# Half of some row maxima taken as differences on ScalarE, and value products in two pieces

**Profile.** How to read it: one execution, slowest core, us unless ns; L and a number is a source line. 1 busy time by engine, 2 the same in 40 slices (tenths; PEclk the granted TensorE clock), 3 DMA queues, 4 the chain that set the end, 5 groups by cost and what they waited for, 6 DMA issues and landing times.

```text
span 490.6 us, 6925 instructions; the slowest of 8 cores (484.9 to 490.6 us)
## 1 busy us (share of the span) xinstructions
PE 420.1 (86%) x2588; PEld 197.7 (40%) x2588; DVE 345.9 (71%) x675; ACT 264.7 (54%) x470; POOL 154.6 (32%) x156
## 2 busy tenths in 40 slices
PE   1696789967577897989899898898888999999997
PEld 1356638446333211212122122123254665566656
DVE  5853657547686898999999999986475873344435
ACT  2674174536354205888988988997824423322240
POOL 2997728980414000100000000054032223222330
PEclk9998979979558755999999999999999999999999
DMA  7993000001001243000000000000000000000002
GB/s 207 261 273 82 0 1 2 0 0 44 1 0 33 53 99 75 2 25 23 1 24 3 23 24 0 24 2 2 1 0 1 1 0 1 0 3 1 0 1 86
DMA packets 16595, 16.92 MB, mean 34 GB/s; under 512 B 2865, under 2 KB 15026, under 8 KB 16562
## 3 DMA queue, kind: packets, MB, share of 16 engines
q1 hardware_dynamic: 16394, 16.37, 12.3%
q10 hardware_dynamic: 168, 0.11, 0.1%
HBM read 12.16 MB, written 1.05 MB: 27 GB/s over the span
## 4 chain that ended last, share of the span: by engine, by line
DVE 37%; PE 35%; ACT 7%; DMA 6%; POOL 5%; SPq 4%; issue 4%; ACTq 0%; DVEq 0%; POOLq 0%
DVE row_max L1653 26%; PE bank L1059 25%; DMA q_stack<-in_L_ffn_Wu_dram 4%; ACT r L1001 4%; SPq L565 3%; DVE r L1450 2%; PE bank L1307 2%; DVE r L1571 2%; PE bank L1295 1%; PE bank L1233 1%; PE bank L1317 1%; POOL k_stack L767 1%; PE bank L1073 1%; POOL rstd L727 1%; POOL x_tok L762 1%
## 5 line engine op out<-in xcount | busy, mean ns | idle before, releaser
L1653 DVE TENSOR_REDUCE row_max<-bank 128x1 f32<-128x512 f32 x256 | 154.7, 680 | 3.8 <-PE bank L1233 3.8
L1001 ACT ACTIVATE r<-bank 128x512 f32<-128x512 f32 x256 | 131.3, 606 | 18.6 <-PE bank L1295 18.5
L1233 PE MATMUL bank<-k_stack,q_stack 64*128 64x512 f16 x256 | 89.4, 421 | 4.7 <-issue 2.4
L1295 PE MATMUL bank<-q_stack,k_stack 64*128 64x512 f16 x256 | 75.4, 389 | 16.5 <-ACT r L1001 7.2
L1307 PE MATMUL bank<-r 128*32 128x512 f32 x512 | 69.1, 612 | 2.3 <-ACT r L1001 1.3
L820 POOL TENSOR_TENSOR r<-r 128x512 f16<-128x512 f32 x32 | 37.5, 1174 | 77.3 <-ACT r L1021 77.3
L1014 ACT ACTIVATE r<-bank 128x512 f32<-128x512 f32 x32 | 19.0, 597 | 75.7 <-PE bank L1059 75.6
L1295 PEld LDWEIGHTS bank<-q_stack,k_stack 64*128 64x128 f16 x256 | 18.1, 94 | 92.9 <-ACT r L1001 74.9
L1722 DVE TENSOR_TENSOR r<-r,bank 128x512 f32<-128x512 f32 x32 | 21.8, 685 | 44.8 <-PE bank L1059 43.5
L1059 PE MATMUL bank<-xT,wg_hi 128*128 128x512 f16 x128 | 43.3, 379 | 1.4 <-DVE xT L1470 1.1
L1059 PE MATMUL bank<-xT,wu_hi 128*128 128x512 f16 x128 | 43.3, 379 | 0.0
(11 more groups left out here) (224 smaller groups left out, 706.3 us busy)
## 6 DMA issues: line engine op xcount, KB each, us to landing
k_stack<-in_L_ffn_Wg_dram SPq DMA_DIRECT2D x1, 2048.0 KB, 12.6
q_stack<-in_L_ffn_Wu_dram SPq DMA_DIRECT2D x1, 2048.0 KB, 21.4
q_stack<-r SPq DMA_DIRECT2D x18, 64.0 KB, 2.3
k_stack<-r SPq DMA_DIRECT2D x18, 64.0 KB, 2.2
x_tok<-in_L_attn_x_dram SPq DMA_DIRECT2D x4, 256.0 KB, 4.1
wd_hi<-in_L_attn_w_dram SPq DMA_DIRECT2D x1, 1024.0 KB, 10.8
wd_lo<-in_L_attn_w_dram SPq DMA_DIRECT2D x1, 1024.0 KB, 13.4
r<-in_L_ffn_Wd_dram SPq DMA_DIRECT2D x4, 256.0 KB, 2.8
```

The costliest lines, as they stand in the source:

```text
L1001: act.activation(probs[:, tile % P_SLOTS, :], col_bank((exp_done, tile + 1))[:], ACT.Exp, scale=SCALE).then_inc(exp_done, 1)
L1233: pe.matmul(bank[row_bank_of(n)][:], qs[rows, g, hh % PH, it * P:(it + 1) * P], ks[rows, g, hh % PH, jb * NB:(jb + 1) * NB], start=True, s ...
L1295: pe.matmul(col_bank((exp_done, tile + 1))[:], ks[rows, g, hh % PH, jt * P:(jt + 1) * P], qs[rows, g, hh % PH, ib * NB:(ib + 1) * NB], sta ...
L1653: dve.tensor_reduce(row_max[:, u % 2, it, hh, jb:jb + 1], bank[row_bank_of(n)][:], AX_X, ALU.max)\
```

**Timings so far.**

- time, median of 3 runs: 492.4 us
- profiled execution: 492.37 us
- its span on the slowest core: 490.6 us
- TensorE busy: 420.1 us, 86%
- VectorE busy: 345.9 us, 71%
- ScalarE busy: 264.7 us, 54%
- GpSimd busy: 154.6 us, 32%
- row maxima (L1653), 256: 154.7 us busy
- share of L1653 in the chain that ended last: 26%

**Reference program.**

```python
x = x + _L0_attn_ref(_layernorm(x, axis=-1), ...)
x = x + _L0_ffn_ref(_layernorm(x, axis=-1), ...)
x = x + _L1_attn_ref(_layernorm(x, axis=-1), ...)
x = x + _L1_ffn_ref(_layernorm(x, axis=-1), ...)

def _L1_attn_ref(x, Wq, bq, Wl, bl, Wk, bk, Wv, bv, Wo, bo):
    ...
    q = (x @ Wq + bq).reshape(B, S, H, Dh)
    latent = x @ Wl + bl
    k = (latent @ Wk + bk).reshape(B, S, H, Dh)
    v = (latent @ Wv + bv).reshape(B, S, H, Dh)
    scores = jnp.einsum('bihd,bjhd->bhij', q, k) * SCALE
    attn = jax.nn.softmax(scores, axis=-1)
    out = jnp.einsum('bhij,bjhd->bihd', attn, v).reshape(B, S, D)
```

**Change tried.** For a pair of row tiles a and b (the first and the second 512 keys of the same queries), TensorE now accumulates b - a in one bank, from the keys and a copy of the first keys that GpSimd has negated. ScalarE writes relu(b - a) to SBUF, and VectorE takes the maximum of a + relu(b - a) in one operation with an accumulated maximum. This is done for ten pairs of the first unit and for two of each later one. The order of row tiles in the first unit is changed for it (both key halves of the first six, then the joined ones), and its tiles 6 to 9 come after the last values of the projection. The differences of the first unit use the column banks. ScalarE's copies of the down weights go to GpSimd, half of the first unit's maxima are sent by the SyncE queue, and the value product of most bursts is cut into two of 256 queries, the first ahead of the fourth column tile.

```diff
-WD_AT = (2, 5) + tuple(BURSTS * e + 4 for e in range(1, EXPERTS - 1))
+FIRST_ROWS = 6
+JOINED = tuple(range(2 * FIRST_ROWS, MAX_TILES, 4))
+MIXED = tuple(MAX_TILES * u + r for u in range(1, UNITS) for r in (18, 26))
+DIFFERENCE = {q + k: 2 * j + k for j, q in enumerate(JOINED) for k in range(2)}
+SUM_OF = {q + 2 + k: 2 * j + k for j, q in enumerate(JOINED) for k in range(2)}
+DIFFERENCE.update({q: 2 * len(JOINED) + j for j, q in enumerate(MIXED)})
+SUM_OF.update({q + 2: 2 * len(JOINED) + j for j, q in enumerate(MIXED)})
+LEAD_DIFFERENCES = sum(n < MAX_TILES for n in DIFFERENCE)
+LEAST = -3.4028234e38
...
-EARLY_ROWS = (2, 6, 10)
-FIRST_ROWS = MAX_TILES // IB
+EARLY_ROWS = (2, 6, 6)
...
         def row_of(n):
 
             u, r = divmod(n, MAX_TILES)
-            if u == 0:
-
-                jb, r = divmod(r, MAX_TILES // IB)
-                return u, (0, 2, 1, 3)[r % GH], r // GH, jb
-            p, jb = divmod(r, IB)
+            for first in (n - 3, n - 2, n - 1, n):
+                if first in JOINED:
+                    p, jb = first % MAX_TILES // IB + (n - first) % 2, 0
+                    break
+                if first in MIXED:
+                    p, jb = first % MAX_TILES // IB + (n - first) % 2, int(n == first + 3)
+                    break
+            else:
+                if u == 0:
+                    jb, p = divmod(r, FIRST_ROWS)
+                else:
+                    p, jb = divmod(r, IB)
             return u, (0, 2, 1, 3)[p % GH], p // GH, jb
...
+        row_bank, row_before, last_in, in_ring = {}, {}, {}, 0
         for n in range(UNITS * MAX_TILES):
-            row_before[n], last_in[row_bank_of(n)] = last_in.get(row_bank_of(n)), n
+            if n in DIFFERENCE and n < MAX_TILES:
+                b = COL_BANK[DIFFERENCE[n] % len(COL_BANK)]
+            else:
+                b = ROW_BANK[in_ring % len(ROW_BANK)]
+                in_ring += 1
+            row_bank[n], row_before[n], last_in[b] = b, last_in.get(b), n
...
+            sp.wait_ge(mT_done, 1)
+            load_maxima(sp, 0, [1])
...
+            def negate_keys(g):
+
+                pool.wait_ge(k_loaded[g] if g else first_k_loaded, STACK_LOADED)
+                pool.tensor_scalar(ks_negated[g], ks[:, g, :, 0:NB], -1.0, 1.0, ALU.mult, ALU.mult)\
+                    .then_inc(k_negated, 1)
+
+            def down_weights(split):
+                pool.wait_ge(split.loaded, split.loaded_at)
+                pool.tensor_copy(split.parts[0], split.staged).then_inc(split.hi_done, 1)
                 lo_parts(split)
+
+            for e in range(2):
+                down_weights(split_d[e])
+            for g in range(GROUPS):
+                negate_keys(g)
+            for e in range(2, EXPERTS):
+                down_weights(split_d[e])
...
+            def excess_of(n):
+
+                k = DIFFERENCE[n]
+                if k >= len(excess):
+                    act.wait_ge(rows_max_done, reduced_by({j: m for m, j in SUM_OF.items()}[k - len(excess)]))
+                act.wait_ge(rows_full, n + 1)
+                act.activation(excess[k % len(excess)], bank[row_bank[n]][:], ACT.Relu).then_inc(excess_done, 1)
...
+            for n in range(MAX_TILES):
+                if n in DIFFERENCE:
+                    excess_of(n)
             maxima_to_rows(0)
             act.wait_ge(mT_done, 1)
-            load_maxima(act, 0)
+            load_maxima(act, 0, [0])
...
             for n in range(UNITS * BURSTS):
                 u, r = divmod(n, BURSTS)
-                if n in WD_AT:
-                    hi_part(split_d[WD_AT.index(n)])
                 if r == BURSTS - 2 and u + 1 < UNITS:
                     maxima_to_rows(u + 1)
                 for hh in range(GH):
@@ -1000,6 +1059,8 @@
                         act.wait_ge(av_done, n - 1)
                     act.activation(probs[:, tile % P_SLOTS, :], col_bank((exp_done, tile + 1))[:], ACT.Exp,
                                    scale=SCALE).then_inc(exp_done, 1)
+                    if n and hh == 1 and AHEAD + GH * (n + 1) in MIXED:
+                        excess_of(AHEAD + GH * (n + 1))
...
+                if n == JOINED[0]:
+                    pe.wait_ge(q1_lo_done, 4)
+                    pe.wait_ge(v1_done, 4)
+                if n in DIFFERENCE:
+                    pe.wait_ge(k_negated, g + 1)
...
-                if row_before[n] is not None:
-                    pe.wait_ge(rows_max_done, row_before[n] + 1)
+                if row_before[n] in DIFFERENCE:
+                    pe.wait_ge(excess_done, DIFFERENCE[row_before[n]] + 1)
+                elif row_before[n] is not None:
+                    pe.wait_ge(rows_max_done, reduced_by(row_before[n]))
+                elif n < 4:
+                    pe.wait_ge(*((q1_lo_done, 2) if n < 2 else (v1_done, 2)))
+
+            def row_product(n, keys, first, last):
+                u, hh, it, jb = row_of(n)
+                g, ib = divmod(u, IB)
+                rows, it = half_rows(hh), it + HT * ib
+                return pe.matmul(bank[row_bank[n]][:], qs[rows, g, hh % PH, it * P:(it + 1) * P],
+                                 keys[rows, hh % PH], start=first, stop=last)
+
+            def row_tile(n):
+
+                wait_for_row(n)
+                g, jb = n // MAX_TILES // IB, row_of(n)[3]
+                row_product(n, ks[:, g, :, jb * NB:(jb + 1) * NB], True, True).then_inc(rows_full, 1)
+
+            def difference(n, part):
+
+                g = n // MAX_TILES // IB
+                if part == 0:
+                    wait_for_row(n)
+                    row_product(n, ks[:, g, :, NB:TOKENS], True, False)
                 else:
-                    pe.wait_ge(*((q1_lo_done, 2) if n < 2 else (v1_done, 2)))
-
-                rows = half_rows(hh)
-                pe.matmul(bank[row_bank_of(n)][:], qs[rows, g, hh % PH, it * P:(it + 1) * P],
-                          ks[rows, g, hh % PH, jb * NB:(jb + 1) * NB],
-                          start=True, stop=True).then_inc(rows_full, 1)
+                    row_product(n, ks_negated[g], False, True).then_inc(rows_full, 1)
...
-            def values(n):
+            def values(n, part):
 
                 u, jt = divmod(n, BURSTS)
                 g, ib = divmod(u, IB)
+                if jt in (0, TT - 1):
+
+                    if part == 0:
+                        return
+                    queries = slice(0, NB)
+                else:
+                    queries = slice(part * NB // 2, (part + 1) * NB // 2)
                 if jt == 0 and u:
                     pe.wait_ge(o_done, u)
                 pe.wait_ge(exp_done, (n + 1) * GH)
                 for hh in range(GH):
-                    last = pe.matmul(bank[OUT_BANK][32 * hh:32 * hh + 32, :], v_aug[:, jt, GH * g + hh, :],
-                                     probs[:, (n * GH + hh) % P_SLOTS, :], start=(jt == 0),
+                    last = pe.matmul(bank[OUT_BANK][32 * hh:32 * hh + 32, queries], v_aug[:, jt, GH * g + hh, :],
+                                     probs[:, (n * GH + hh) % P_SLOTS, queries], start=(jt == 0),
                                      stop=(jt == TT - 1))
-                last.then_inc(av_done, 1)
+                if part:
+                    last.then_inc(av_done, 1)
...
-            for n in range(EARLY_ROWS[2], AHEAD):
-                if n == FIRST_ROWS:
-
-                    pe.wait_ge(q1_lo_done, 4)
-                    pe.wait_ge(v1_done, 4)
-                    pe.wait_ge(v_ones_done, 1)
+            for n in range(EARLY_ROWS[2], 2 * FIRST_ROWS):
                 row_tile(n)
-                if n == MAX_TILES + 5:
+            for n in range(2 * FIRST_ROWS, MAX_TILES, 4):
+                for part in range(2):
+                    for k in range(2):
+                        difference(n + k, part)
+                for k in range(2, 4):
+                    row_tile(n + k)
+            for n in range(MAX_TILES, AHEAD):
+                row_tile(n)
+                if n == MAX_TILES + 3:
+                    pe.wait_ge(excess_done, LEAD_DIFFERENCES)
                     maxima(0)
+            pe.wait_ge(v_ones_done, 1)
...
+                mixed = row in MIXED
                 for hh in range(GH):
                     column_tile(n, hh)
-                    if row < UNITS * MAX_TILES:
+                    if mixed and hh < 2:
+                        difference(row, hh)
+                        if hh == 1:
+                            row_tile(row + 1)
+                            row_tile(row + 2)
+                            row += 3
+                    elif row < UNITS * MAX_TILES and not (mixed and hh == 3):
                         row_tile(row)
                         row += 1
+                    if n and hh == GH - 2:
+                        values(n - 1, 0)
                 if n < CATCH_UP:
                     for _ in range(GH):
                         row_tile(row)
                         row += 1
                 if n:
```

(61 more changed lines are left out.)

**Predicted.** The prediction took VectorE's row maxima to bound the kernel. Gains of 3.9 + 0.6 + 4 + 0.5 = 9.0 us off 492.4 us gave 483.4 us, between 478.5 and 488.5 us.

**After the run.** Change in run time: -0.71%.

The changed kernel takes 487.19 us (median of ten runs) against 491.98 us for the kernel before (median of ten); the ratio is 0.9929 with a 95% interval of 0.9904 to 0.9953. Two of those ten runs of the kernel before fell in a slower state (532 us), which the ratio leaves out and the median of 491.98 us does not. The ratio says faster by 0.7%, 3.5 us (2.3 to 4.7 us): 487.19 us lies inside the range of the prediction, but the gain is about two fifths of the 9.0 us that its sum gave.

The account below looks back on a forecast made before the run.

Parts of the forecast that it names:

- What bounds the kernel is VectorE's row maxima: From 165.96 to 303.74 us the chain stays on VectorE's row maxima, 31 in 18.27 us, 0.59 us each.
- a gain of 4 us from the seven later units: Later units: two maxima less each save 7 us in all after the dearer operation; little over half counted, 4 us.
- ScalarE's load as a soft limit: Later units: ScalarE busy 26.94 of 30 us; a unit of 18.9 us would leave it 95% busy.
- the other side: Rival: Relus and doubled value products lengthen each of 64 bursts by 0.15 us, 497.5 us; 0.05 for slower by over 1%.
- Relus between exponentials: Later units: a Relu stands between ScalarE's exponentials, a reason to count 4 us of the 7 us.
- Ten maxima fewer: First unit: ten maxima at 0.59 us are 5.9 us, less 1 and 1 us, leaving 3.9 us.
- dearer operations: First unit: joined operations cost 0.1 us more each, perhaps a short instruction for the maximum 0.1 us too; 1 us in all.
- the later start of row tiles 6 to 9: First unit: these rows are no longer issued ahead of the last values, costing perhaps 1 us at the start.
- TensorE kept up: First unit: TensorE at half clock keeps up, as neighbouring row products lie in different halves of the array; no time counted.
- a second DMA queue: First unit: its first maxima now leave from two queues, a gain of 0.6 us.
- Values in two pieces: Later units: column products get in earlier, extra loads and short products take much back; 0.5 us gained for both.

**Why the prediction was right in direction and wrong in size.**

**The main cause.** Later units had more than one bound at nearly the same length, and only one of them was relieved. Before the change a unit (32 row maxima, eight bursts of four column products) took 19.87 us and VectorE was busy for 69.69 of 70 us, so it looked like the one engine that set the pace. But ScalarE and TensorE also went round a loop of the same length: a burst's last column product waits for the exponential that frees its bank, the value products stand behind it, and the next burst's first column product, for which ScalarE waits, stands behind them. With two maxima less for VectorE in each unit, no Relu, no wait for one, and whole value products, VectorE was busy for 65.95 of 70 us, and five units still took 99.33 us, against 99.36 us before. A relieved VectorE was worth nothing there. The loop stands in the trace of the kernel before as well, core 0:

```profile
232.35 0.39 PE L1295 MATMUL bank<-q_stack,k_stack 64*128 64x512 f16 x1
...
232.78 2.07 ACT L1001 ACTIVATE r<-bank 128x512 f32<-128x512 f32 x4 [0.33 <-PE bank L1295]
...
233.43 0.39 PE L1295 MATMUL bank<-q_stack,k_stack 64*128 64x512 f16 x1 [0.25 <-ACT r L1001]
...
233.75 1.06 PE L1307 MATMUL bank<-r 128*32 128x512 f32 x8
...
234.75 0.39 PE L1295 MATMUL bank<-q_stack,k_stack 64*128 64x512 f16 x1
```

The burst's fourth column product (233.43) waits for the first exponential to free its bank, the values follow it, and the next burst begins behind them, 2.40 us after this one. ScalarE waits 0.33 us in such a turn. With the value products in two pieces that loop gets shorter. With all 32 maxima a unit VectorE is then what holds the five units up, at 98.88 us, busy for 69.62 of 70 us; with 30, neither Relus nor waits, and the third products still made, they take 97.67 us, so relieving VectorE is worth 1.21 us there. TensorE, busy for 68.81 of 70 us there, is then the likely next bound; no run tests that. The real pairs then add 0.38 us with the Relus on ScalarE and 2.33 us with VectorE's wait for their results, which gives 100.38 us, more than before. The joined pairs of the later units are a loss: in the traces the seven units of the changed kernel are 1.49 + 1.50 + 0.85 = 3.84 us longer than those of the kernel with joined pairs in the first unit alone. The whole times agree, but their intervals just overlap: 0.9875 (0.9823 to 0.9928) of the time of the kernel before with pairs in the first unit alone, 0.9929 (0.9904 to 0.9953) with all of them.

**"What bounds the kernel is VectorE's row maxima": true of the first unit, but not the only bound in the later ones.** This is the step that failed. The prediction expected a gain of 4 us from the seven later units, a little over half of the 7 us that VectorE was to be relieved of; six of them, measured between the copies of the transposed maxima, lost 1.15 us on core 0, and the stage up to the second unit's copy another 1.93 us. It counted ScalarE's load as a soft limit, and took no measure of the loop above. The trace of before had signs of it: ScalarE was busy for 26.94 us of 30 and still waited for column products 18 times in 70 us. The time fell, and stayed inside the stated range, by the first unit alone. The prediction did name the other side, that exponentials and TensorE already wait for each other, but it gave only 0.05 to a slowdown, took 0.15 us lost in each burst, and blamed the Relus on ScalarE and the value products in pieces. The five units lost 1.02 us, 0.03 us a burst, and neither of the two was the main reason: the Relus on ScalarE cost 0.38 us, and the pieces helped.

**Which wait the Relu makes.** The prediction feared Relus between exponentials. On ScalarE they cost little, 0.38 us in five units. The wait of VectorE, which comes after ScalarE has finished the exponential in front of the Relu, cost six times that. It spreads, because VectorE holds the row banks meanwhile: a row product that waits for a bank keeps the products that the kernel issues behind it waiting too. This is a burst with a pair in the changed kernel, core 0:

```profile
229.29 0.39 PE L1379 MATMUL bank<-q_stack,k_stack 64*128 64x512 f16 x1
...
229.52 0.38 PE L1303 MATMUL bank<-w_hi,q_stack 64*128 64x512 f16 x1
229.72 1.08 ACT L1060 ACTIVATE r<-bank 128x512 f32<-128x512 f32 x2 [0.29 <-PE bank L1379]
229.74 0.42 PE L1303 MATMUL bank<-k_stack,q_stack 64*128 64x512 f16 x2
...
230.00 0.38 PE L1379 MATMUL bank<-q_stack,k_stack 64*128 64x512 f16 x1
230.37 0.09 PEld L1303 LDWEIGHTS bank<-k_stack,q_stack 64*128 64x128 f16 x1 [0.49 <-DVE row_max L1771]
...
230.69 0.64 PE L1398 MATMUL bank<-r 128*32 128x256 f32 x8
230.69 0.60 ACT L1022 ACTIVATE w_lo<-bank 128x512 f32<-128x512 f32 x1
...
231.26 0.39 PE L1379 MATMUL bank<-q_stack,k_stack 64*128 64x512 f16 x1
231.44 0.69 DVE L1764 CUSTOM_DVE_ANT_0 w_lo<-bank,w_lo 128x512 f32<-128x512 f32 x1 [0.53 <-ACT w_lo L1022]
...
231.57 0.64 PE L1398 MATMUL bank<-r 128*32 128x256 f32 x8
...
232.15 0.39 PE L1379 MATMUL bank<-q_stack,k_stack 64*128 64x512 f16 x1
```

The burst lasts 2.86 us (229.29 to 232.15) on TensorE; an ordinary one with pieces is 2.21 us (232.15 to 234.36). The row product at 230.37 waits 0.49 us for a bank, and the fourth column product comes 1.97 us after the first, against 1.32 us in the ordinary burst (232.15 to 233.47). The difference is complete at about 229.9, the Relu starts at 230.69 behind two exponentials, and VectorE was idle for 0.53 us before it could join.

**The first unit: right in the sum, by two terms that missed in opposite ways.** Ten maxima fewer were put at 3.9 us, after 1 us for dearer operations and 1 us for the later start of row tiles 6 to 9. Measured on core 0, the stage fell by 4.19 us; no run has the first unit's pairs taken out alone. The dearer operations were oversized: 0.685 us, the mean duration of a sum of a bank and an SBUF tile, was held against 0.59 us from start to start, though a plain maximum lasts 0.680 us by the same measure. The joined operation costs 0.61 us from start to start, so ten of them cost 0.1 to 0.2 us and not 1 us. The later start was undersized: VectorE waited 1.37 us there. TensorE kept up, as was expected: from 165 to 172 us, at a granted clock of 0.74, VectorE was busy for 6.95 us. The Trainium skill (VectorE: DVE Perf Modes, "Two Vector instructions with no wait between them") says that an operation with an accumulator output is two instructions; the trace agrees, with a read of 0.08 us behind each joined maximum, and it overlaps with the next one.

**The way from the first maxima to the first column product: mis-sized, and given back.** 0.6 us was counted for a second DMA queue. From ScalarE's copy of the maxima to the first column product the time fell by 0.74 us (4.22 to 3.48 us; no run has the second queue taken back alone), and the earlier place of the transposes brought 1.84 us more, which the prediction had not priced. But the second unit's stage grew by 1.93 us, as VectorE still had the leading maxima of that unit to do. With the transposes moved two tiles back, the first column product came 1.14 us later and that stage was 2.08 us shorter, at the same time for the whole (487.48 us), so their early place is worth nothing in the end.

**Values in two pieces: the sign was right.** 0.5 us was taken for all. They save 0.47 us in five units without the later pairs (99.35 against 98.88 us) and 1.74 us with them. They shorten the loop but cost TensorE time: eight half products take 0.57 us until the next column product and eight whole ones 0.99 us, so two pieces are 0.15 us dearer, and there is one more turn from column products to value products in the burst. The Trainium skill (TensorEngine Tiling (Array Packing), "Key Properties") says that changing the tiling mode drains the engine. The trace fits that: from the last column product of a group to the first value product it is 0.32 us, and from one column product to the next 0.22 us. It does not show how much of this 0.1 us is the drain.

**What stays open.** 0.67 us on core 0 came ahead of the row maxima, and the median of the cores says 1.56 us; the profiled executions of all kernels differ there by more than that from core to core (150.36 to 154.74 us before), so it isn't credited to the change. The median rest of the program is 0.56 us longer after the change, and it varies from 164.5 to 168.4 us over the cores of the two profiles, with granted clocks between 0.66 and 1.00 in stretches of 10 us between 355 and 375 us, where TensorE has waited.

**What to carry to other kernels.**

An engine that is 99% busy need not be the only bound: before its work is handed to others, look for a loop through the other engines of the same length, such as a product that waits for the bank its own consumer frees. Its mark is a short wait that comes back turn after turn on an engine that isn't the busiest, here 0.33 us of ScalarE in most bursts. One run with the relieved engine's work and waits simply left out would have shown how little lay behind it: nothing with whole value products, 1.21 us in five units with pieces. A pair of operations joined across three engines turns a stream that one engine works through alone into a chain of waits; it paid where the receiving engines stood idle (the first unit) and lost where they were paced against each other.

**What the runs showed of the hardware.**

- A joined operation on VectorE that adds a PSUM bank to an SBUF tile and accumulates the maximum runs at 0.61 us from start to start for 128x512 in f32, against 0.59 to 0.60 us for a plain maximum of a bank. The durations of single ones, 0.69 us and 0.68 us, overlap with the next and don't say what one costs.
- Stage lengths of the steady part repeat to a few hundredths of a us over the eight cores of a run (99.34 to 99.36 us before, 100.37 to 100.39 us after), where the granted clock is 1.00. One profile is enough there to tell theories apart that the whole time cannot. In one run two cores took 106.4 us in that part, at a granted clock of 0.81 from 200 to 260 us, with the other six at 99.3 us.
- TensorE was granted half its clock (0.50, that is 1.2 GHz) in the first unit of the kernel before, from 170 to 180 us on core 4, where it made one row product for each maximum of 0.6 us and was busy by the records for 9.63 of 10 us.
